# Redistributing w2's matmuls around attention and packing the last w1 group in a two-layer transformer kernel

### What is the reference?

```python
def _layer(x, wqkv, qs, ksc, wo, lg, lb, w1, b1, w2, b2):
    h = shift_token(x)
    q, k, v = jnp.split(h @ wqkv, 3, axis=-1)
    q = l2norm(to_heads(q)) * qs; k = l2norm(to_heads(k)) * ksc
    q, k = rotary_xpos(q, k)
    o = local_attention(q, k, v)          # window 512 and the one before it
    x = x + o @ wo
    h = shift_token(x)
    mu = h.mean(-1, keepdims=True); var = h.var(-1, keepdims=True)
    h = (h - mu) / jnp.sqrt(var + 1e-05) * lg + lb
    h = h @ w1 + b1                       # 1024 -> 2 * 2730
    a, g = jnp.split(h, 2, axis=-1)
    h = a * jax.nn.gelu(g, approximate=False)
    return x + h @ w2 + b2                # 2730 -> 1024
```

### What does the change do?

The last pair of w1 becomes one group: the 42 gate columns stand in its columns 0 to 41, the 42 value columns in 64 to 105, and its second group of 8 matmuls is left out. Gelu reads partitions 0 to 63 of the group's result, and the value half is taken from partitions 64 to 127 of the same bank; w2's last 42 rows and the biases are packed to match. `fill_edges` now puts 62 matmuls among the chunks (two fewer at each of the 9 places where products with v stand), 14 after them, 16 before the output product, 4 after it and 80 after the sums. So four w2 groups instead of three end after the sums, and three of them are added within VectorE's part of the norm, at i = 1, 2, 4, the fourth behind it. The squares for the sums (`ysq`) get four buffers instead of two.

```diff
--- before.py
+++ after.py
@@ -20,6 +20,7 @@
 DH = 64
 HID = 2730
 PAIRS = 22
+LAST = (PAIRS - 1) * 128
 NTC = 8
 NSTEP = 2 * NW
 BF = ml_dtypes.bfloat16
@@ -77,12 +78,15 @@
     w1p = np.zeros((2, D, 2, PAIRS * 128), np.float32)
     w1p[:, :, 0, 0:HID] = w1[:, :, HID:]
     w1p[:, :, 1, 0:HID] = w1[:, :, 0:HID]
+    w1p[:, :, 0, LAST + 64:HID + 64] = w1[:, :, LAST:HID]
+    w1p[:, :, 1, LAST:] = 0.0
     p["w1"] = np.ascontiguousarray(
         w1p.reshape(2, 8, 128, 2, PAIRS, 128).transpose(0, 4, 2, 1, 3, 5)
         .reshape(2, PAIRS, 128, 2048))
     w2 = np.asarray(inputs["L0_ffn_w2"], np.float32)
     w2p = np.zeros((2, PAIRS * 128, D), np.float32)
-    w2p[:, 0:HID] = w2
+    w2p[:, 0:LAST] = w2[:, 0:LAST]
+    w2p[:, LAST + 64:HID + 64] = w2[:, LAST:]
     p["w2"] = np.ascontiguousarray(
         w2p.reshape(2, PAIRS, 128, 8, 128).transpose(0, 3, 2, 1, 4)
         .reshape(2, 8, 128, PAIRS * 128))
@@ -96,6 +100,8 @@
     b1p = np.zeros((2, 2, PAIRS * 128), np.float32)
     b1p[:, 0, 0:HID] = b1[:, HID:]
     b1p[:, 1, 0:HID] = b1[:, 0:HID]
+    b1p[:, 0, LAST + 64:HID + 64] = b1[:, HID + LAST:]
+    b1p[:, 1, LAST + 64:HID + 64] = b1[:, LAST:HID]
     b1c = b1p.reshape(2, 2, PAIRS, 128).transpose(3, 0, 1, 2).reshape(128, 2 * 2 * PAIRS)
     p["cols"] = np.ascontiguousarray(np.concatenate(
         [cols(inputs["L0_ffn_ln_g"]).reshape(128, 16), cols(inputs["L0_ffn_ln_b"]).reshape(128, 16),
@@ -147,14 +153,21 @@
     return PV_SLOT4 if n % NW == 0 else PV_SLOT5
 
 
+LATE_AT = (1, 2, 4)
+
 CB = [0]
 for _n in range(NSTEP):
     CB.append(CB[-1] + 4 * nch(_n))
 
 
 def fill_edges(n):
-    per = [80 // (4 * nch(n))] * (4 * nch(n)) if 0 <= n < NSTEP else []
-    rest = [6, 16, 8, 66] if per else [176]
+    per = []
+    if 0 <= n < NSTEP:
+        for j in range(4 * nch(n)):
+            p, ci = divmod(j, nch(n))
+            full = 20 // nch(n)
+            per.append(full - 2 if p and ci in pv_slot(n) else full)
+    rest = [14, 16, 4, 80] if per else [176]
     e = [0]
     for x in per + rest:
         e.append(e[-1] + x)
@@ -254,7 +267,7 @@
     rl = at("rl", [128, 512], F32, R1 + 4096)
     rs = at("rs", [128, 512], F32, R1 + 6144)
     nb = at("nb", [128, 512], F32, R1 + 8192)
-    ysq = [at(f"ysq{i}", [128, 512], BF16, R1 + 10240 + 1024 * i) for i in range(2)]
+    ysq = [at(f"ysq{i}", [128, 512], BF16, R1 + (10240, 11264, 4096, 5120)[i]) for i in range(4)]
     efd = [at(f"efd{i}", [128, 512], F32, R1 + 12288 + 2048 * i) for i in range(2)]
     efp = [at(f"efp{i}", [128, 512], F32, R1 + 16384 + 2048 * i) for i in range(2)]
     o += 20480
@@ -654,6 +667,9 @@
                 mm = pe.matmul(out=PS[:, 2 * (k % 2) + ga, :],
                                lhsT=w1sl[K % 4][:, kc, ga * 128:(ga + 1) * 128],
                                rhs=h2n[:, kc, :], start=(j == 0), stop=(j == 7))
+            if k == PAIRS - 1:
+                mm.then_inc(pe_w1, 2)
+                break
             mm.then_inc(pe_w1, 1)
 
     def pe_unit(pe, n, u):
@@ -780,7 +796,7 @@
             pe.matmul(out=PS[:, 4, :], lhsT=ones_m[:], rhs=hv(kc, n % NW, 0, 512),
                       start=(kc == 0), stop=(kc == NKC - 1))
             pe.wait_ge(a_ysq, n * 8 + kc + 1)
-            pe.matmul(out=PS[:, 5, :], lhsT=ones_m[:], rhs=ysq[kc % 2][:],
+            pe.matmul(out=PS[:, 5, :], lhsT=ones_m[:], rhs=ysq[kc % 4][:],
                       start=(kc == 0), stop=(kc == NKC - 1)).then_inc(pe_st, 1)
 
     def pe_prog(pe):
@@ -980,8 +996,12 @@
         act.wait_ge(pe_w1, 2 * K + 1)
         if K >= 2:
             act.wait_ge(v_ff, K - 1)
-        act.activation(out=gel[k % 2][:], in_=PS[:, 2 * (k % 2), :], func=AF.Gelu,
-                       bias=b1_c(s // NW, 0, k)).then_inc(a_ge, 1)
+        if k < PAIRS - 1:
+            act.activation(out=gel[k % 2][:], in_=PS[:, 2 * (k % 2), :], func=AF.Gelu,
+                           bias=b1_c(s // NW, 0, k)).then_inc(a_ge, 1)
+        else:
+            act.activation(out=gel[k % 2][64:128, :], in_=PS[0:64, 2 * (k % 2), :], func=AF.Gelu,
+                           bias=b1_c(s // NW, 0, k)[0:64, :]).then_inc(a_ge, 1)
 
     def act_chunk(act, n, j):
         p, ci = divmod(j, nch(n))
@@ -1014,9 +1034,9 @@
         l, w = divmod(n, NW)
         for kc in range(NKC):
             act.wait_ge(v_y, n * 8 + kc + 1)
-            if kc >= 2:
-                act.wait_ge(pe_st, n * 8 + kc - 1)
-            act.activation(out=ysq[kc % 2][:], in_=hv(kc, w, 0, 512), func=AF.Square
+            if kc >= 4:
+                act.wait_ge(pe_st, n * 8 + kc - 3)
+            act.activation(out=ysq[kc % 4][:], in_=hv(kc, w, 0, 512), func=AF.Square
                            ).then_inc(a_ysq, 1)
         act.wait_ge(pe_st, n * 8 + 8)
         act.activation(out=rs[:], in_=PS[:, 4, :], func=AF.Square).then_inc(a_ln, 1)
@@ -1183,9 +1203,17 @@
             dve.wait_ge(a_ge, K + 1)
             if k == 0 and s:
                 dve.wait_ge(pe_w2, s * 8)
-            dve.scalar_tensor_tensor(out=ffn[:, k, :], in0=PS[:, 2 * (k % 2) + 1, :],
-                                     scalar=b1_c(s // NW, 1, k), in1=gel[k % 2][:],
-                                     op0=ALU.add, op1=ALU.mult).then_inc(v_ff, 1)
+            if k < PAIRS - 1:
+                dve.scalar_tensor_tensor(out=ffn[:, k, :], in0=PS[:, 2 * (k % 2) + 1, :],
+                                         scalar=b1_c(s // NW, 1, k), in1=gel[k % 2][:],
+                                         op0=ALU.add, op1=ALU.mult).then_inc(v_ff, 1)
+            else:
+                if s == 0:
+                    dve.memset(ffn[0:64, k, :], 0.0)
+                dve.scalar_tensor_tensor(out=ffn[64:128, k, :], in0=PS[64:128, 2 * (k % 2), :],
+                                         scalar=b1_c(s // NW, 1, k)[64:128, :],
+                                         in1=gel[k % 2][64:128, :],
+                                         op0=ALU.add, op1=ALU.mult).then_inc(v_ff, 1)
         if n >= NSTEP:
             return
         if n + 1 < NW:
@@ -1372,12 +1400,10 @@
             dve.wait_ge(v_ln, 2 * n + 2)
             late = groups_done(n, J + 3) if s >= 0 else []
             for i in range(5):
-                if i == 1 and late:
-                    dve_yc(dve, s, late[0])
-                if i == 4 and late:
-                    dve_yc(dve, s, late[1])
+                if i in LATE_AT and late:
+                    dve_yc(dve, s, late[LATE_AT.index(i)])
                 dve_lnk(dve, n, i)
-            for c in late[2:]:
+            for c in late[len(LATE_AT):]:
                 dve_yc(dve, s, c)
             if s >= 0 and s % NW < NW - 1:
                 dve.wait_ge(p_e, n * 3 + 3)
```

### Where does the old version spend its time?

One profiled execution on the slowest core, in us unless ns is written; L12 is line 12 of the kernel. 1 busy time (PEld: TensorE's weight loads), 2 busy tenths in 40 slices (PEclk: granted clock), 3 DMA queues, 4 the chain that ended last, 5 costly groups with the idle time before them and its releaser, 6 DMA issues.

```text
span 3592.9 us, 48079 instructions; the slowest of 8 cores (3579.0 to 3592.9 us)
## 1 busy us (share of the span) xinstructions
PE 3168.5 (88%) x15754; PEld 1405.4 (39%) x15754; DVE 1550.6 (43%) x2334; ACT 1524.1 (42%) x2163; POOL 591.5 (16%) x649
## 2 busy tenths in 40 slices
PE   1477889898998989999999999999999997999996
PEld 0133333333343433434344444444444443444443
DVE  1453444444353534343434343535353432136557
ACT  1443435344444434443444434343434342145656
POOL 2140211203040302121203030303030301000000
PEclk7589999999999999999999999999999999999997
DMA  9159663646455563634333333333333325313222
GB/s 163 53 138 201 171 168 120 159 152 139 151 147 141 154 155 105 177 111 144 120 123 118 117 121 114 124 113 128 126 116 134 107 102 188 129 48 106 94 83 100
DMA packets 109808, 463.60 MB, mean 129 GB/s; under 512 B 12320, under 2 KB 20640, under 8 KB 100768
## 3 DMA queue, kind: packets, MB, share of 16 engines
q1 hardware_dynamic: 102480, 407.62, 33.2%
q0 software_dynamic: 7088, 52.90, 10.1%
HBM read 470.43 MB, written 72.35 MB: 151 GB/s over the span
## 4 chain that ended last, share of the span: by engine, by line
PE 67%; DVE 9%; DMA 8%; ACT 7%; issue 7%; another core or an unknown queue 1%; POOL 0%; DVEq 0%; ACTq 0%; SPq 0%; POOLq 0%
PE ps L654 30%; PE ps L676 8%; PE ps L759 7%; PE ps L862 6%; DMA w1sl<-w1s 5%; PE ps L739 4%; PE ps L772 3%; DVE efd L1273 3%; PE ps L865 2%; PE ps L720 2%; DVE o_asm L1254 2%; ACT pT L998 1%; PE ps L883 1%; PE ps L897 1%
## 5 line engine op out<-in xcount | busy, mean ns | idle before, releaser
L654 PE MATMUL ps<-h2n,w1sl 128*128 128x512 bf16 x5632 | 1298.4, 385 | 136.4 <-DMA w1sl<-w1s 78.9
L654 PEld LDWEIGHTS ps<-h2n,w1sl 128*128 128x128 bf16 x5632 | 548.4, 99 | 787.3 <-issue 184.9
L759 PE MATMUL ps<-ffn,w2sl 128*128 128x512 bf16 x2816 | 670.7, 381 | 14.6 <-DMA w2sl<-w 11.2
L1186 DVE SCALAR_TENSOR_TENSOR ffn<-ps,c_cols,gel 128x512 bf16<-128x512 f32 x352 | 264.1, 750 | 774.9 <-PE ps L654 584.5
L983 ACT ACTIVATE gel<-ps,c_cols 128x512 bf16<-128x512 f32 x352 | 242.1, 688 | 556.3 <-PE ps L654 555.3
L759 PEld LDWEIGHTS ps<-ffn,w2sl 128*128 128x128 bf16 x2816 | 261.5, 98 | 332.4 <-issue 63.0
L998 ACT ACTIVATE pT<-ps,negm 128x1024 bf16<-128x1024 f32 (+3 forms) x312 | 325.7, 1079 | 133.9 <-PE ps L720 133.5
L629 POOL TENSOR_TENSOR efp<-yh,rs 128x512 f32<-128x512 bf16 x48 | 75.8, 1579 | 1602.2 <-DVE nb L1370 1602.2
L575 POOL TENSOR_TENSOR t<-qc,tab 128x512 f32<-128x512 bf16 x128 | 162.8, 1272 | 654.6 <-ACT qc L924 426.8
L1244 DVE TENSOR_TENSOR pT<-pT,c_mask_pf 128x512 bf16<-128x512 bf16 (+1 forms) x312 | 113.3, 363 | 290.8 <-ACT pT L998 289.6
L862 PE MATMUL ps<-xnT,W 128*128 128x512 bf16 x1024 | 230.8, 379 | 1.2 <-DVE yh L1262 1.2
(11 more groups left out here) (134 smaller groups left out, 3052.9 us busy)
## 6 DMA issues: line engine op xcount, KB each, us to landing
w1sl<-w1s SPq DMA_DIRECT2D x330, 512.0 KB, 3.6
w2sl<-w2s SPq DMA_DIRECT2D x120, 704.0 KB, 4.4
W<-wqks SPq DMA_DIRECT2D x45, 1024.0 KB, 8.7
x<-x SPq DMA_DIRECT2D x32, 512.0 KB, 3.6
out<-x SPq DMA_DIRECT2D x32, 512.0 KB, 2.6
xr<-x SPq DMA_DIRECT2D x28, 512.0 KB, 6.1
w1sl<-w POOLq DMA_DIRECT2D x22, 512.0 KB, 9.6
w1s<-w1sl SPq DMA_DIRECT2D x22, 512.0 KB, 8.4
```

Of the source, the lines that this page charges most:

```text
L654: mm = pe.matmul(out=PS[:, 2 * (k % 2) + ga, :], lhsT=w1sl[K % 4][:, kc, ga * 128:(ga + 1) * 128], rhs=h2n[:, kc, :], start=(j == 0), stop ...
L759: mm = pe.matmul(out=PS[:, c % 2, :], lhsT=w2sl[C % 2][:, fk, :], rhs=ffn[:, fk, :], start=(fk == 0), stop=(fk == PAIRS - 1))
L1186: dve.scalar_tensor_tensor(out=ffn[:, k, :], in0=PS[:, 2 * (k % 2) + 1, :], scalar=b1_c(s // NW, 1, k), in1=gel[k % 2][:], op0=ALU.add, op ...
```

### How long did it take before?

| | us |
|---|---|
| median of 3 runs (3598.13 to 4047.1) | 4019.76 |
| fastest of them | 3598.13 |
| the profiled execution: its time | 3594.53 |
| its span, slowest core (cores: 3579.0 to 3592.9) | 3592.9 |
| PE (TensorE) busy | 3168.5 (88%) |
| DVE (VectorE) busy | 1550.6 (43%) |
| ACT (ScalarE) busy | 1524.1 (42%) |
| POOL (GpSimd) busy | 591.5 (16%) |

### What was expected?

TensorE, its work and its waits, was taken to bound the 16 steps. The terms 28 - 12 + 34 + 0 + 15 = 65 us take 3595 to 3530 us, range 3500 to 3562.

### Did it help?

Faster: a run takes 2.9% less time than it did.

The kernel after takes 0.9707 of the time before (95% interval 0.9679 to 0.9735): 105 us less than 3597 us (the mean of 3598.13 and 3595.93). Its profiled execution took 3493.41 us with a span of 3491.8 us; the granted clock of its cores lay between 0.959 and 0.963. Runs that the chip disturbed are left out of every ratio here.

The account below looks back on a forecast made before the run.

Parts of the forecast that it names:

- one more addition on VectorE: In the layer norm after the sums: the added VectorE addition lengthens the norm by 0.75 us a step.
- the waits of TensorE in attention: Last head pair's o_asm wait: 1.3 us covered; earlier pairs wait 0.44 us more at up to three places; about even.
- The gelu: Last w1 gelu, no longer hidden behind the value group, precedes attention's first exp: costs 0.8 us a step, 12 us.
- the sums: Sums, paced by squares (0.60 us against 0.44 for two matmuls): four squares made ahead gain 1 us a step, 15 us.
- The norm: Wait for h2n after the late matmuls: fourteen more matmuls there win some 2.3 us a step, 34 us over 15 steps.
- Packing: Last w1 pair: 8 matmuls fewer a step, 128 in all, at 0.218 us each, gain 28 us.
- Transfers: Waits for w1's slabs, 78.9 us in 8 places, may swallow part of the gain if transfers set the pace.
- a gain beyond 2%: Whole kernel: below 3523 us if the longer norm stays hidden; called likelier than 2% slower, no chance given.

### Why it came out faster than forecast

The forecast was 65 us faster (3530 us, range 3500 to 3562); it was 105 us. The main cause of the 105 us is that the layer norm on the other engines set the end of its stretch, and matmuls were moved under it. From the last sum to the end of the first w1 pair a step takes 21.6 us (21.58 to 21.72 in seven kernels, whether 66 or 80 matmuls of w2 run in between). Moving 14 matmuls, 14 x 0.218 = 3.05 us, from ahead of the sums to behind them therefore takes 3.05 us out of each step: 43 us in 14 steps, and with 66 late again, all else as changed, the kernel took 55 us more. The new distribution of w2 alone, squares and w1 as before, brought 59 of the 105 us.

Two steps of the forecast failed, and two terms were mis-sized. It let one more addition on VectorE lengthen the norm by 0.75 us a step, and the norm didn't grow at all; and it put the waits of TensorE in attention at nothing, where they brought 0.99 us a step, half of it by the clock, which it left out. The gelu was charged at 0.8 us and cost 0.37; the sums were to give 1 us and gave 1.27. Point by point:

- **The norm was forecast at 34 us, 2.3 a step; it was 3.05 a step.** What failed is the 0.75 us for the added addition. From the last sum to the last h2n it took 19.5 us before and after (1010.32 - 990.85 and 986.99 - 967.48, the start of the late matmuls taken as the end of the sums). VectorE's part of the norm shows why, with GpSimd's instruction beside it; before:

```profile
1000.02 1.53 POOL L632 TENSOR_TENSOR efp<-efp,nb 128x512 f32<-128x512 f32 x1
...
1000.34 1.75 DVE L1273 TENSOR_TENSOR efd<-yl,rs 128x512 f32<-128x512 bf16 x1
```

  and after, the first product of the norm, then the same place as above, and the last h2n:

```profile
971.57 0.69 DVE L1301 TENSOR_TENSOR efd<-yl,rs 128x512 f32<-128x512 bf16 x1
971.61 1.67 POOL L642 TENSOR_TENSOR efp<-yh,rs 128x512 f32<-128x512 bf16 x1 [111.02 <-DVE nb L1398]
...
976.66 1.53 POOL L645 TENSOR_TENSOR efp<-efp,nb 128x512 f32<-128x512 f32 x1
976.99 0.74 DVE L1290 SCALAR_TENSOR_TENSOR yh<-ps,c_cols,yh 128x512 bf16<-128x512 f32 x1
...
977.65 1.09 DVE L1301 TENSOR_TENSOR efd<-yl,rs 128x512 f32<-128x512 bf16 x1
...
986.17 0.82 ACT L1058 ACTIVATE h2n<-efd,c_cols 128x512 bf16<-128x512 f32 x1 [1.44 <-DVE efd L1304]
```

  The product `efd` (L1273 before, L1301 after) takes 0.69 us at the start of the norm, where it begins 0.04 us ahead of GpSimd's first instruction, and 1.75 us in the middle of the norm, where GpSimd's is already running. There its end hangs on GpSimd's: it comes 0.54 us after it before (1002.09 and 1001.55) and 0.55 us after it in the kernel after (978.74 and 978.19), although the product began 0.67 us later beside GpSimd. With the addition ahead of it, addition and product take from 976.99 to 978.74, 1.75 us together: the addition filled time in which the product would have been held up. With 66 late matmuls again and this addition gone, the product took 1.75 us and ended 11.26 us after the sums, as it did with the addition. The Trainium skill, "SBUF — State Buffer", section "Who interferes with whom", says that a VectorE instruction with two SBUF inputs contends with a GpSimd instruction that reads SBUF, and that one with at most one SBUF input, outside the two-port modes, does not. The addition reads PSUM and one SBUF tile and took 0.74 us beside GpSimd as elsewhere: the trace agrees.

- **The waits of TensorE in attention were forecast as even; they brought 0.99 us a step, 14 us.** The forecast let the wait ahead of the last head pair's product with v fall by 1.3 us and the waits of the earlier pairs grow by 0.44 at up to three places. The first held (2.30 to 1.00 us). Of the others only two grew, by 0.43 each, and these are waits for an exp (pT), not for the division (o_asm, which stays at 0.29 and 0.22 us); before and after:

```profile
951.29 0.40 PE L720 MATMUL ps<-qT,kT 64*128 64x384 bf16 x4 [0.33 <-ACT pT L998]
...
960.73 0.39 PE L720 MATMUL ps<-qT,kT 64*128 64x384 bf16 x4 [0.39 <-ACT pT L998]
```

```profile
931.77 0.40 PE L736 MATMUL ps<-qT,kT 64*128 64x384 bf16 x4 [0.76 <-ACT pT L1018]
...
940.35 0.39 PE L736 MATMUL ps<-qT,kT 64*128 64x384 bf16 x4 [0.82 <-ACT pT L1018]
```

  So with the distribution alone, attention without its 10 moved matmuls (2.18 us) is 0.49 us shorter. The other 0.50 us is the clock, which the forecast left out. The last product with v in step s = 5 before, its window, and the window of step s = 3 after (the clock is the third number from the end):

```profile
1369.13 3.97 PE L739 MATMUL ps<-pT,vt 128*128 128x512 bf16 x16 [2.29 <-DVE o_asm L1254]
```

```profile
1369.10:1372.90 3.80, 3.77 (x16) 2.02 (x17) 0.00 (x0) 0.00 (x0) 0.00 (x0) 0.55 0.02 4
```

```profile
949.40:951.60 2.20, 2.13 (x16) 1.42 (x17) 0.59 (x1) 0.00 (x0) 0.00 (x0) 1.00 0.16 64
```

  Behind a wait of 2.3 us the clock fell in 40 of 112 steps before, mostly to the lower of its two levels (0.55 in the mean of this stretch), and 16 matmuls took 3.97 us instead of 2.33. Behind waits of at most 1.0 us it fell in none of 448 steps of the four kernels with the new distribution.

- **Packing was forecast at 28 us, less 12 for the late gelu.** The 28 us are about right: w1 is 1.61 us a step shorter, 1.74 by count. The gelu costs less than forecast, 0.37 us a step instead of 0.8 (attention with packing and distribution against the distribution alone). ScalarE's table load for exp and TensorE's first wait for an exp, before and after:

```profile
933.24 1.28 ACT L998 ACT_TABLE_LOAD   x1 [1.41 <-PE ps L720]
...
935.79 0.40 PE L720 MATMUL ps<-qT,kT 64*128 64x384 bf16 x4 [0.49 <-ACT pT L998]
```

```profile
914.58 1.28 ACT L1018 ACT_TABLE_LOAD   x1
...
917.13 0.39 PE L736 MATMUL ps<-qT,kT 64*128 64x384 bf16 x4 [0.82 <-ACT pT L1018]
```

  The table load stood ahead of the first exp before, too, and there was a wait already; only the gelu's shift came on top.

- **The sums were forecast at 1 us a step; they gave 1.27.** The times per square (0.60 us) and per two matmuls (0.44) were right, and eight times their difference is 1.28; the forecast counted less. The sums now go at TensorE's own pace: 3.46 us for 16 matmuls is 0.216 each.

- **Transfers swallowed little.** The waits for w1's slabs are 77.3 us, 78.9 before. The first step, which the forecast took at the price of the others, gave 6.9 us.

So the sum's price per step was 65 / 15 = 4.3 us, and 6.6 was measured: 0.75 more for the norm, 0.99 for the waits in attention with the clock, 0.4 for the gelu and 0.27 for the sums, less 0.1 for w1. No term had the wrong sign; the ones charged against the change were too high. The forecast did name a gain beyond 2% as the likelier of its alternatives, "if the longer norm stays hidden"; the 0.75 us of the norm, 11 us in 15 steps, would have taken it to 3519 us, and the rest, down to 3492, lies in the other terms.

The times of the parts alone don't add up to 105 us. Packing alone brought 9 us, but 21 on top of the distribution; the four squares alone 9, but 25 on top of both; with the distribution's 59 that makes 105 us in this order. These are times of the slowest core, good to 5 us for the parts alone and to 12 for the differences, so the intervals overlap or touch. In the mean of the cores the squares shorten a step by the same in both places, 1.17 us alone and 1.19 on top of the others; the kernels differ in how far the slowest core lies behind, and why was not settled. Packing brings 0.73 us a step alone and 1.42 on top of the distribution. Of this difference 0.40 is the clock in the last product with v (alone it fell in 64 of 112 steps, with the distribution in none), 0.21 lies in w1 and is open.

### What carries over to other kernels?

Find the chain on other engines that sets the end of a stretch, and move filler from ahead of its start to beneath it: as long as that chain is longer than what runs beside it, each matmul moved is won whole. How many fit can be estimated from the stretch's length less its matmuls at full pace: before, 21.65 - 82 x 0.216 = 3.9 us, room for some 18 matmuls, of which 14 were used. The list of waits shows less than that. A short wait of TensorE can cost more than its length if the clock falls behind it, so look at the granted clock of the stretch after each wait. Price an added instruction on the engine of that chain from what stands at its place, since one that doesn't contend with a neighbour can fill time in which another would be held up.

### What did the runs show of the hardware?

- A wait of TensorE of 2.3 us was enough for the granted clock to fall in some executions of the same stretch and not in others: 40 of 112 before, 64 of 112 with packing alone, 22 of 112 with four squares alone; 0 of 448 after waits of at most 1.0 us. Why the share differs between kernels with the same wait wasn't settled. The Trainium skill, "TensorE: Matmul & The Clock Gate", Part 1, says that the throttled state is the default and activity releases it. The trace agrees in that the clock fell behind a wait and stood at 1.00 again in the matmuls after the 16 (0.53 and 0.55 in the mean of the 16, which took 4.00 and 3.97 us instead of 2.33).
- A VectorE instruction of the norm with two SBUF inputs that began while a GpSimd instruction of the norm was running ended 0.54 to 0.56 us after that one's end, wherever in it it had begun (768 cases in the kernel before, 744 in the kernel after, over all cores).
- A lower clock can hide a wait from the list. In step s = 3 before, the first w1 pair has 2.13 us listed, and its 16 matmuls then take 5.12 us to the next work, at a granted clock of 0.68; in step s = 1 they take 5.03 us at 1.00, of which TensorE is busy for 3.61, with a second wait of 1.42 us listed inside. Windows on the two, and the second wait:

```profile
1007.38:1012.50 5.12, 5.12 (x17) 1.90 (x18) 2.77 (x4) 2.94 (x4) 1.48 (x2) 0.68 0.00 0
618.16:623.19 5.03, 3.61 (x17) 1.61 (x18) 2.77 (x4) 2.94 (x4) 1.49 (x2) 1.00 0.00 0
```

```profile
621.25 2.10 PE L654 MATMUL ps<-h2n,w1sl 128*128 128x512 bf16 x9 [1.42 <-ACT h2n L1038]
```

  Here the lower clock cost 0.1 us, since the last h2n sets the end in both. Over s = 1 to 13 before, the clock fell at this place in 34 of 104 steps, and the stretch from the last sum took 22.0 us there and 21.5 in the others (medians); with 80 late matmuls it fell in none.
